# Placing and splitting the composed weights: one full-size split on GpSimd instead of three pieces on VectorE

## Chip, core and metric

The kernel runs on one core of one Trainium2 chip. The metric is the device time of one execution in microseconds, lower is better. The engines are called by their short names: PE (TensorE, matmuls), ACT (ScalarE), DVE (VectorE), POOL (GpSimd), SP (its queue issues DMAs). Each engine runs its own instructions in program order and waits on semaphores for the others.

## What is computed

There are 64 samples `x[b]` of 64 channels by 1024 positions, and 64 style vectors of 128. Four blocks run one after another, each with a residual sum:

```
for k in range(4):  x = x + cond_k(x, style)
cond_k: for i, typ in ('same', 'upsample', 'same', 'downsample'):
    s      = style @ mod_w[i].T + mod_b[i]                 # one scale per sample and input channel
    weight = SCALE * w[i] * s[:, None, :, None]            # own weights for each sample, 64 x 64 x 3
    weight = weight * rsqrt(sum(weight**2, (2, 3)) + 1e-8)[:, :, None, None]
    x      = conv(x, weight) + bias                        # up: stride-2 transposed, then a blur
                                                           # down: a blur first, then stride 2
```

The result has to be close to a float32 computation, so the kernel splits every matmul operand into a rounded part ("high", type fp32r) and the rest ("low") and adds three products, high by high, low by high and high by low.

## The kernel before

**Layout.** Even and odd positions of a sample lie on the two halves of the 128 partitions, so one sample is a tile of 128 by 513. `C` is 64.

**Work of a sample.** The first layer is `conv0` (6 matmuls of 512 columns): PE writes `z` to PSUM, ACT rounds it to `zh` (L471), DVE takes the rest `zl` (L637). Layers two to four with their blurs are composed into one filter `G` for each sample, and `convg` (12 matmuls) applies it; DVE adds the result to X (`xnew`, L647). ACT and DVE split X into `xh` (L462) and `xl` (L631) for the next `conv0`. The few positions at the ends, where the composed filter doesn't hold, go through small "edge" stages with PE, DVE and POOL.

**The composed filter.** It is made for four samples at a time, a quad `q` (`QS` = 4): `v_products(q)` on PE, the scaling `vf` on DVE (L657), the split into `vh` on ACT and `vl` on DVE (L662, L663), then `g_products(q)` on PE, whose result lies in PSUM as 4 taps of 64 columns on each partition half and each sample. `gscale` (DVE, L673) copies it to `gp`, 128 by 1024, multiplied by a table. `convg` wants 8 taps with every second one shifted by a partition half. So for each half quad `h` (two samples), ACT's `ghi` makes `gh` in three instructions (L500 the straight taps, L501 and L502 the taps moved to the other partition half), and DVE's `glo` makes `gl` in three: the difference (L679) and two copies within `gl` to the other half (L682, L683).

**Order.** All five engines run the same loop `for n in range(-6, 256)`, one iteration a sample, 8 samples a step (`GS`), 32 steps. A line says at which iteration a piece of work is due:

```
def g_at(n):                      # the quad whose g_products is due in iteration n: n = 4q - 4
    q, i = divmod(n + G_LEAD, QS)
    return q if i == 0 and 0 <= q < NQ else None
```

`v_at` is the same with a lead of 6, so `v_products(q)` ends PE's iteration 4q - 6, and the split of V on DVE (`vlo`) is in DVE's iteration 4q - 5. PE's iteration is `conv0(n+1)`, setup matmuls, `g_products`, edge stages, `convg(n)`, `v_products`. DVE's is `xlo(n+2)`, `xnew(n-1)`, `zlo(n+1)`, `vlo`, setup, edge, `vfull`, `glo`, `gscale`. ACT's is `xhi(n+2)`, `zhi(n+1)`, `ghi`, `vhi`, setup, `w3hi`. POOL's is the end of a sample (`finish`, the last block alone), edge stages, `w3lo`, `w3s` (the scaled third-layer weights, L782, L788, L789). "Setup" makes the tables and split weights of the next block; its stages lie in the 16 iterations of steps 0 and 1, 2 and 3, and 4 and 5, `SPLIT_W` and `R_TAP1` in the seventh of them, `SPLIT_R` in the eleventh.

`gp` is one buffer. PE's `v_products(q+1)` waits until `gp` of quad q is read out of PSUM (`pe.wait_ge(s["gp"], q)`), because both products share two PSUM banks. `gh` and `gl` have three buffers each.

Of the kernel before, what the change touches and what calls it, by code (L numbers as in the profile page):

```python
# [7 lines left out]
F32 = mybir.dt.float32  # L8
F32R = mybir.dt.float32r
ALU = mybir.AluOpType  # L10
# [14 lines left out]
QS = 4  # L25
# [32 lines left out]
def build(nc, x, pack, taps, w3in, small, out):  # L58
    ctx = ExitStack()
    with ctx:  # L60
        def sb(name, shape, dt=F32):
            return ctx.enter_context(nc.sbuf_tensor(name, shape, dt))
# [41 lines left out]
        vl = sb("vl", [128, 2, QS, C], F32R)  # L104
        gp = sb("gp", [128, QS, 4, C])
        gh = [sb(f"gh{i}", [128, QS // 2, 8, C], F32R) for i in range(3)]
# [14 lines left out]
        def xcols(lo, n):  # L121
# [30 lines left out]
            "xb", "oed",  # L152
            "w3q", "w3h", "w3l", "V", "vf", "vh", "vl", "G", "gp", "gh", "ghs", "glr", "gl",

# [95 lines left out]
        def _(pe):  # L250
# [68 lines left out]
            def convg(n):  # L319
                q, i, b = n // QS, n % QS, n % 2  # L320
                pe.wait_ge(s["zlo"], n + 1)
                if i % 2 == 0:
                    pe.wait_ge(s["ghs"], 2 * q + 1 + i // 2)
                    pe.wait_ge(s["gl"], 2 * q + 1 + i // 2)
# [106 lines left out]
        def _(act):  # L431
# [60 lines left out]

            def ghi(h):


                act.wait_ge(s["gp"], h // 2 + 1)
                if h >= 3:
                    act.wait_ge(s["convg"], 2 * (h - 2))
                src, dst = gp[:, 2 * (h % 2):2 * (h % 2) + 2, :, :], gh[h % 3]
                act.activation(dst[:, :, 0:8:2, :], src, ACT.Copy).then_inc(s["gh"], 1)  # L500
                act.activation(dst[C:128, :, 1:8:2, :], src[0:C], ACT.Copy)  # L501
                act.activation(dst[0:C, :, 1:6:2, :], src[C:128, :, 1:4, :], ACT.Copy).then_inc(s["ghs"], 1)  # L502

            w3hi(0)
            for n in range(FIRST, NN):
                if 0 <= n + 2 < NN:
                    xhi(n + 2)
                if 0 <= n + 1 < NN:
                    zhi(n + 1)
                for half in range(2):  # L510
                    if g_at(n - 1 - half) is not None:
                        ghi(2 * g_at(n - 1 - half) + half)
                if v_at(n - 1) is not None:
# [11 lines left out]
        def _(dve):  # L525
# [95 lines left out]

            link(dve.memset(Bk[:, 0, :], 0.0))
            dve.wait_ge(s["c_small"], 16)
            for stage in (SQUARES, STYLE, R_TAP0, DEMOD, SPLIT_W, R_TAP1, NEWTON, TABLES, R_TAP2, SPLIT_R):
# [39 lines left out]

            def gscale(q):

                st, k, b, sl = where(q * QS)
                dve.wait_ge(s["G"], q + 1)
                if q >= 1:
                    dve.wait_ge(s["ghs"], 2 * q)  # L670
                pg = ps[:, VG:VG + 2, :].rearrange("p k (o s c) -> p s (k o) c", s=QS, c=C)
                t1 = tab["T1"][:, k, b:b + QS].unsqueeze(2).unsqueeze(3).broadcast_to([128, QS, 4, C])
                dve.tensor_tensor(gp[:, :, :, :], pg, t1, ALU.mult).then_inc(s["gp"], 1)  # L673

            def glo(h):

                dve.wait_ge(s["gh"], h + 1)
                dst = gl[h % 3]
                dve.tensor_tensor(dst[:, :, 0:8:2, :], gp[:, 2 * (h % 2):2 * (h % 2) + 2, :, :],  # L679
                                  gh[h % 3][:, :, 0:8:2, :].bitcast(F32), ALU.subtract).then_inc(s["glr"], 1)  # L680
                dve.wait_ge(s["glr"], h + 1)
                dve.tensor_copy(dst[C:128, :, 1:8:2, :], dst[0:C, :, 0:8:2, :].bitcast(F32))  # L682
                dve.tensor_copy(dst[0:C, :, 1:6:2, :], dst[C:128, :, 2:8:2, :].bitcast(F32)).then_inc(s["gl"], 1)  # L683

# [34 lines left out]
            for n in range(FIRST, NN):  # L719
# [11 lines left out]
                if n >= -2 and edge_at(n)[0] is not None:  # L731
                    edge(*edge_at(n))
                if v_at(n) is not None:
                    vfull(v_at(n))
                for half in range(2):
                    if g_at(n - 1 - half) is not None:
                        glo(2 * g_at(n - 1 - half) + half)
                if g_at(n) is not None:
                    gscale(g_at(n))
                if n < -2 and edge_at(n)[0] is not None:  # L740
# [5 lines left out]
        def _(pool):  # L746
            counts, open_ = {}, {}

# [19 lines left out]
            for a in (zh[0], zh[1], zl[0], zl[1]):  # L768
                link(pool.memset(a[:, :].bitcast(F32), 0.0))
            for a in gh + gl:  # L770
                link(pool.memset(a[0:C, :, 7, :].bitcast(F32), 0.0))
            sig(pool.memset(en[:, :, :, :], 0.0), "z0")
# [11 lines left out]
            def w3lo(q):  # L784
                pool.wait_ge(s["w3h"], q + 1)
                fence()
                hi = w3h[:, :, :, :].bitcast(F32)
                link(pool.tensor_tensor(w3h[C:128, 1], w3q[C:128, 1], hi[C:128, 1], ALU.subtract))  # L788
                sig(pool.tensor_tensor(w3l[:, :, :], w3q[:, 0], hi[:, 0], ALU.subtract), "w3l")  # L789

            def x_ends(st):
# [115 lines left out]
            for n in range(FIRST, NN):  # L907
# [9 lines left out]
                if n >= 0 and st + 1 < NS:  # L917
                    for at, stage in ((2, edge_x), (3, edge_z), (4, edge_u), (6, edge_s), (7, edge_o)):
                        if i == at:
                            stage(st + 1)  # L920
                if v_at(n + 1) is not None and v_at(n + 1) > 0:
                    w3lo(v_at(n + 1))
# [61 lines left out]
```

## Time and profile before

| | us |
|---|---|
| median of 3 runs (lowest, highest) | 1500.14 (1499.04, 1500.45) |
| the profiled execution | 1500.14 |
| its span, first to last instruction | 1498.2 |
| PE busy | 1464.8 |
| DVE busy | 1027.5 |
| ACT busy | 691.5 |
| POOL busy | 477.2 |

The profile is of one execution. Its span is 1.94 us shorter than that execution's time. The busy time of an engine is the sum of its instructions; what an engine waited for stands in the view of waits, and which work set the end stands in the chain. The rest of the reading is from the timeline, which gives single instructions with their start and duration.

### The profile page before, as it was taken

The numbers are of one execution on the slowest core, as the hardware profiler recorded it, in microseconds if no ns is written. First come the engines' busy times: TensorE is split into PE (matmuls) and PEld (weight loads), VectorE is DVE, ScalarE is ACT, GpSimd is POOL, SyncE is SP. The second block draws the span as 40 slices with busy tenths as digits, with TensorE's granted clock in tenths as the row PEclk, the third lists the DMA queues.
The fourth block names the chain that finished last, engine by engine and source line by source line (L and its number), as shares of the span: only waits on it lengthen the run. The fifth ranks groups of instructions, "written<-read, shape, count | busy, mean of one in ns | idle before, by whom it ended". The sixth has DMA issues, their size and how long they took to land.

```text
span 1498.2 us, 22888 instructions
## 1 busy us (share of the span) xinstructions
PE 1464.8 (98%) x7980; PEld 1208.7 (81%) x7980; DVE 1027.5 (69%) x1780; ACT 691.5 (46%) x1110; POOL 477.2 (32%) x1148
## 2 busy tenths in 40 slices
PE   3999999999999999999999999999999999999998
PEld 3788888888888888888888888888888888888886
DVE  6687888876666666666666666666666666666664
ACT  2444435445544444445554444444555444444454
POOL 2233232333323332223342223233333233223330
PEclk9799999999999999999999999999999999999999
DMA  5000000003320000001331000000232000000011
GB/s 195 1 1 1 1 1 1 1 15 85 85 57 0 1 1 1 1 1 29 85 92 22 1 1 1 1 1 1 57 94 62 1 1 1 1 1 1 1 43 71
DMA packets 19217, 38.16 MB, mean 25 GB/s; under 512 B 1824, under 2 KB 1824, under 8 KB 19104
## 3 DMA queue, kind: packets, MB, share of 16 engines
q1 hardware_dynamic: 18816, 35.95, 8.9%
q8 instruction: 65, 1.06, 0.3%
q10 hardware_dynamic: 288, 0.75, 0.1%
q14 instruction: 48, 0.39, 0.1%
HBM read 19.88 MB, written 16.81 MB: 24 GB/s over the span
## 4 chain that ended last, share of the span: by engine, by line
PE 97%; DVE 1%; DMA 0%; POOL 0%; ACT 0%; issue 0%; SPq 0%; DVEq 0%; POOLq 0%; ACTq 0%
PE ps L297 30%; PE ps L299 28%; PE ps L298 28%; PE ps L303 3%; PE ps L304 3%; PE ps L399 1%; PE ps L407 1%; PE ps L383 1%; PE ps L391 1%; PE ps L256 1%; PE ps L392 0%; PE ps L393 0%; DMA tp<-taps_in 0%; DVE gl L679 0%; DVE vf L657 0%; DVE X L563 0%
## 5 line engine op out<-in xcount | busy, mean ns | idle before, releaser
L471 ACT ACTIVATE zh<-ps,t_bx 128x512 fp32r<-128x512 f32 x256 | 176.4, 689 | 749.6 <-PE ps L299 749.6
L297 PE MATMUL ps<-zh,gh 128*128 128x512 f32 x1024 | 417.2, 407 | 0.0
L299 PE MATMUL ps<-zh,gl 128*128 128x512 f32 x1024 | 404.5, 395 | 0.0
L298 PE MATMUL ps<-zl,gh 128*128 128x512 f32 x1024 | 404.4, 395 | 0.0
L637 DVE SCALAR_TENSOR_TENSOR zl<-ps,t_bx,zh 128x512 fp32r<-128x512 f32 x256 | 190.9, 746 | 93.0 <-ACT zh L471 91.1
L631 DVE SCALAR_TENSOR_TENSOR xl<-X,t_S,xh 128x513 fp32r<-128x513 f32 x256 | 198.7, 776 | 56.1 <-ACT xh L462 53.8
L297 PEld LDWEIGHTS ps<-zh,gh 128*128 128x128 f32 x1024 | 192.7, 188 | 49.2
L299 PEld LDWEIGHTS ps<-zh,gl 128*128 128x128 f32 x1024 | 193.6, 189 | 46.3
L647 DVE SCALAR_TENSOR_TENSOR X<-ps,t_D,X 128x511 f32<-128x511 f32 x256 | 190.4, 744 | 55.1 <-PE ps L299 54.7
L298 PEld LDWEIGHTS ps<-zl,gh 128*128 128x128 f32 x1024 | 193.8, 189 | 40.4
L297 PE MATMUL ps<-xh,w0h 128*128 128x512 f32 x512 | 207.1, 404 | 4.7 <-DVE xl L631 4.7
L299 PE MATMUL ps<-xh,w0l 128*128 128x512 f32 x512 | 203.4, 397 | 0.0
L298 PE MATMUL ps<-xl,w0h 128*128 128x512 f32 x512 | 203.2, 397 | 0.0
L462 ACT ACTIVATE xh<-X,t_S 128x513 fp32r<-128x513 f32 x256 | 183.2, 716 | 1.2
L657 DVE TENSOR_TENSOR vf<-ps,t_E 128x768 f32<-128x768 f32 x64 | 61.2, 957 | 138.2 <-PE ps L304 138.2
L788 POOL TENSOR_TENSOR w3h<-w3q,w3h 64x256 fp32r<-64x256 f32 x64 | 47.3, 740 | 311.9 <-ACT w3h L485 311.7
L297 PEld LDWEIGHTS ps<-xh,w0h 128*128 128x128 f32 x512 | 96.5, 188 | 24.7 <-DVE xl L631 5.0
L299 PEld LDWEIGHTS ps<-xh,w0l 128*128 128x128 f32 x512 | 96.6, 189 | 23.8
L298 PEld LDWEIGHTS ps<-xl,w0h 128*128 128x128 f32 x512 | 96.9, 189 | 18.5
L297 PE MATMUL ps<-vh,rh 128*128 128x256 f32 x384 | 109.5, 285 | 2.2 <-DVE vl L663 2.2
L298 PE MATMUL ps<-vl,rh 128*128 128x256 f32 x384 | 109.5, 285 | 0.0
L299 PE MATMUL ps<-vh,rl 128*128 128x256 f32 x384 | 109.4, 285 | 0.0
(138 smaller groups left out, 2168.0 us busy)
## 6 DMA issues: line engine op xcount, KB each, us to landing
X<-x_in SPq DMA_DIRECT2D x32, 513.0 KB, 5.3
out_x<-X SPq DMA_DIRECT2D x64, 256.5 KB, 4.0
pk<-pack_in SPq DMA_DIRECT2D x3, 480.0 KB, 12.5
tp<-taps_in SPq DMA_DIRECT2D x4, 192.0 KB, 12.1
pk<-pack_in ACTq DMA_DIRECT2D x1, 480.0 KB, 3.8
w3f<-w_in ACTq DMA_DIRECT2D x1, 256.0 KB, 4.6
misc<-small_in SPq DMA_DIRECT2D x1, 58.5 KB, 3.2
```

The costliest lines, as they stand in the source:

```text
L297: pe.matmul(out_ap, ah, bh, start=first, stop=False, skip_group_check=True)
L298: pe.matmul(out_ap, ah, bl, start=False, stop=False, skip_group_check=True)
L299: return pe.matmul(out_ap, al, bh, start=False, stop=last, skip_group_check=True)
L303: pe.matmul(out_ap, ah, b, start=first, stop=False, skip_group_check=True)
L304: return pe.matmul(out_ap, al, b, start=False, stop=last, skip_group_check=True)
L462: act.activation(xh[n % 2][:, 0:XW], X[:, sl, :], ACT.Copy, scale=tab["S0"][:, k, b:b + 1]) \
L471: act.activation(zh[n % 2][:, ZPAD:ZPAD + M], ps[:, ZP + n % 2, :], IDENT, bias=tab["bx"][:, k, b:b + 1]).then_inc(s["zhi"], 1)
L631: dve.scalar_tensor_tensor(xl[n % 2][:, 0:XW], X[:, sl, :], tab["S0"][:, k, b:b + 1], xh[n % 2][:, 0:XW].bitcast(F32), ALU.mult, ALU.subtr ...
L637: dve.scalar_tensor_tensor(zl[n % 2][:, ZPAD:ZPAD + M], ps[:, ZP + n % 2, :], tab["bx"][:, k, b:b + 1], zh[n % 2][:, ZPAD:ZPAD + M].bitcas ...
L647: dve.scalar_tensor_tensor(X[:, sl, 1:M], ps[:, OP + n % 2, 1:M], tab["D3"][:, k, b:b + 1], X[:, sl, 1:M], ALU.mult, ALU.add).then_inc(s[" ...
L657: dve.tensor_tensor(vf[:, :, :, :], pv, e, ALU.mult).then_inc(s["vf"], 1)
L788: link(pool.tensor_tensor(w3h[C:128, 1], w3q[C:128, 1], hi[C:128, 1], ALU.subtract))
```

## The change

The scaled weights are put straight into the 8-tap layout when they leave PSUM. `gp` becomes 128 by 2048 and is zeroed once at the start by DVE (POOL's six memsets of `gh` and `gl` go). DVE's `gplace` does the scaling and placing in four instructions of 64 partitions, two (`part` 0) in iteration 4q - 4 and two (`part` 1) in 4q - 3. ACT's `ghi` then rounds a whole half quad with one 128 by 1024 instruction, both halves in iteration 4q - 2 (before, the first was in 4q - 3). The low part is one 128 by 1024 subtraction for each half, and it is issued on POOL in iteration 4q - 2, ahead of `w3lo` and `w3s` and behind the edge stages; for the first quad alone DVE does it (`glo0`). The signal `gp`, and with it the wait of `v_products`, comes from `part` 1. The semaphores `ghs` and `glr` go.

```diff
-        gp = sb("gp", [128, QS, 4, C])
+        gp = sb("gp", [128, QS, 8, C])
@@ PE convg
                 if i % 2 == 0:
-                    pe.wait_ge(s["ghs"], 2 * q + 1 + i // 2)
                     pe.wait_ge(s["gl"], 2 * q + 1 + i // 2)
@@ ACT
-            def ghi(h):
-                act.wait_ge(s["gp"], h // 2 + 1)
-                if h >= 3:
-                    act.wait_ge(s["convg"], 2 * (h - 2))
-                src, dst = gp[:, 2 * (h % 2):2 * (h % 2) + 2, :, :], gh[h % 3]
-                act.activation(dst[:, :, 0:8:2, :], src, ACT.Copy).then_inc(s["gh"], 1)
-                act.activation(dst[C:128, :, 1:8:2, :], src[0:C], ACT.Copy)
-                act.activation(dst[0:C, :, 1:6:2, :], src[C:128, :, 1:4, :], ACT.Copy).then_inc(s["ghs"], 1)
+            def ghi(q):
+                act.wait_ge(s["gp"], q + 1)
+                for h in (2 * q, 2 * q + 1):
+                    if h >= 3:
+                        act.wait_ge(s["convg"], 2 * (h - 2))
+                    act.activation(gh[h % 3][:, :, :, :], gp[:, 2 * (h % 2):2 * (h % 2) + 2, :, :], ACT.Copy).then_inc(s["gh"], 1)
...
-                for half in range(2):
-                    if g_at(n - 1 - half) is not None:
-                        ghi(2 * g_at(n - 1 - half) + half)
+                if g_at(n - 2) is not None:
+                    ghi(g_at(n - 2))
@@ DVE
+            dve.memset(gp[:, :, :, :], 0.0)
...
-            def gscale(q):
+            def gplace(q, part):
                 st, k, b, sl = where(q * QS)
-                dve.wait_ge(s["G"], q + 1)
-                if q >= 1:
-                    dve.wait_ge(s["ghs"], 2 * q)
+                if part == 0:
+                    dve.wait_ge(s["G"], q + 1)
+                    if q >= 1:
+                        dve.wait_ge(s["gl"], 2 * q)
                 pg = ps[:, VG:VG + 2, :].rearrange("p k (o s c) -> p s (k o) c", s=QS, c=C)
-                t1 = tab["T1"][:, k, b:b + QS].unsqueeze(2).unsqueeze(3).broadcast_to([128, QS, 4, C])
-                dve.tensor_tensor(gp[:, :, :, :], pg, t1, ALU.mult).then_inc(s["gp"], 1)
-
-            def glo(h):
-                dve.wait_ge(s["gh"], h + 1)
-                dst = gl[h % 3]
-                dve.tensor_tensor(dst[:, :, 0:8:2, :], gp[:, 2 * (h % 2):2 * (h % 2) + 2, :, :],
-                                  gh[h % 3][:, :, 0:8:2, :].bitcast(F32), ALU.subtract).then_inc(s["glr"], 1)
-                dve.wait_ge(s["glr"], h + 1)
-                dve.tensor_copy(dst[C:128, :, 1:8:2, :], dst[0:C, :, 0:8:2, :].bitcast(F32))
-                dve.tensor_copy(dst[0:C, :, 1:6:2, :], dst[C:128, :, 2:8:2, :].bitcast(F32)).then_inc(s["gl"], 1)
+                for row in (0, 1):
+                    if part == 0:
+                        src, dst = pg[0:C], gp[row * C:row * C + C, :, row:8:2, :]
+                        t1, ns = tab["T1"][0:C, k, b:b + QS], 4
+                    else:
+                        src, dst = pg[C:128, :, 1:4], gp[row * C:row * C + C, :, 1 + row:6 + row:2, :]
+                        t1, ns = tab["T1"][C:128, k, b:b + QS], 3
+                    t1 = t1.unsqueeze(2).unsqueeze(3).broadcast_to([C, QS, ns, C])
+                    ins = dve.tensor_tensor(dst, src, t1, ALU.mult)
+                if part == 1:
+                    ins.then_inc(s["gp"], 1)
+
+            def glo0():
+                for h in range(2):
+                    dve.wait_ge(s["gh"], h + 1)
+                    dve.tensor_tensor(gl[h][:, :, :, :], gp[:, 2 * h:2 * h + 2, :, :], gh[h][:, :, :, :].bitcast(F32),
+                                      ALU.subtract).then_inc(s["gl"], 1)
...
+                if n == -2:
+                    glo0()
                 if v_at(n) is not None:
                     vfull(v_at(n))
-                for half in range(2):
-                    if g_at(n - 1 - half) is not None:
-                        glo(2 * g_at(n - 1 - half) + half)
-                if g_at(n) is not None:
-                    gscale(g_at(n))
+                for part in range(2):
+                    if g_at(n - part) is not None:
+                        gplace(g_at(n - part), part)
@@ POOL
-            for a in gh + gl:
-                link(pool.memset(a[0:C, :, 7, :].bitcast(F32), 0.0))
...
+            def glo(q):
+                if q == 0:
+                    return
+                for h in (2 * q, 2 * q + 1):
+                    pool.wait_ge(s["gh"], h + 1)
+                    sig(pool.tensor_tensor(gl[h % 3][:, :, :, :], gp[:, 2 * (h % 2):2 * (h % 2) + 2, :, :],
+                                           gh[h % 3][:, :, :, :].bitcast(F32),
+                                           ALU.subtract), "gl")
...
+                if g_at(n - 2) is not None:
+                    glo(g_at(n - 2))
                 if v_at(n + 1) is not None and v_at(n + 1) > 0:
                     w3lo(v_at(n + 1))
```

## Rows read from the trace of the kernel before

**Rows 1.** The page: busy time of each engine
```profile
PE 1464.8 (98%) x7980; PEld 1208.7 (81%) x7980; DVE 1027.5 (69%) x1780; ACT 691.5 (46%) x1110; POOL 477.2 (32%) x1148
```

**Rows 2.** The page: the chain that ended last, shares by engine
```profile
PE 97%; DVE 1%; DMA 0%; POOL 0%; ACT 0%; issue 0%; SPq 0%; DVEq 0%; POOLq 0%; ACTq 0%
```

**Rows 3.** Groups by line: busy us, mean ns, idle before
```profile
L679 DVE TENSOR_TENSOR gl<-gp,gh 128x512 fp32r<-128x512 f32 x128 | 88.3, 690 | 0.7 <-ACT gh L500 0.6
L673 DVE TENSOR_TENSOR gp<-ps,t_T 128x1024 f32<-128x1024 f32 x64 | 77.8, 1216 | 41.7 <-PE ps L304 41.5
...
L682 DVE CAST gl<-gl 64x512 fp32r<-64x512 f32 x128 | 55.4, 433 | 4.4
L683 DVE CAST gl<-gl 64x384 fp32r<-64x384 f32 x128 | 49.8, 389 | 1.7
...
L491 ACT ACTIVATE vh<-vf 128x768 fp32r<-128x768 f32 x64 | 53.5, 836 | 9.1 <-DVE vf L657 9.1
```

**Rows 4.** Single lines of DVE: duration ns minimum/median/maximum
```profile
L631 DVE SCALAR_TENSOR_TENSOR xl<-X,t_S,xh x256: 736/754/1122, 38.1 to 1480.8; 128x513 fp32r<-128x513 f32 x128
...
L637 DVE SCALAR_TENSOR_TENSOR zl<-ps,t_bx,zh x256: 732/745/754, 48.6 to 1488.0; 128x512 fp32r<-128x512 f32 x128
```

**Rows 5.** Timeline, 110 to 113 us: start and duration in us
```profile
110.82 0.81 DVE L683 CAST gl<-gl 64x384 fp32r<-64x384 f32 x1
...
111.66 1.12 DVE L631 SCALAR_TENSOR_TENSOR xl<-X,t_S,xh 128x513 fp32r<-128x513 f32 x1
...
110.63 0.78 POOL L788 TENSOR_TENSOR w3h<-w3q,w3h 64x256 fp32r<-64x256 f32 x1 [5.30 <-ACT w3h L485]
...
111.48 0.74 POOL L789 TENSOR_TENSOR w3l<-w3q,w3h 128x256 fp32r<-128x256 f32 x1
```

**Rows 6.** Timeline of POOL: tensor_tensor of 24 and 256 elements
```profile
525.65 0.23 POOL L813 TENSOR_TENSOR xe<-X,Bk 64x24 f32<-64x24 f32 x1
...
21.89 0.72 POOL L789 TENSOR_TENSOR w3l<-w3q,w3h 128x256 fp32r<-128x256 f32 x1
```

**Rows 7.** Timeline, iterations 2 to 4 of an ordinary step: ACT, PE
```profile
524.76 0.69 ACT L471 ACTIVATE zh<-ps,t_bx 128x512 fp32r<-128x512 f32 x1 [0.53 <-PE ps L299]
...
534.91 0.28 PE L297 MATMUL ps<-vh,rh 128*128 128x256 f32 x1
```

**Rows 8.** Timeline, iterations 6 to 8 of that step: POOL, DVE, PE
```profile
551.06 0.46 POOL L841 TENSOR_TENSOR ve<-b 64x40 f32<-64x40 f32 x2
...
552.11 0.96 DVE L657 TENSOR_TENSOR vf<-ps,t_E 128x768 f32<-128x768 f32 x1 [3.05 <-PE ps L304]
...
554.52 0.76 DVE L631 SCALAR_TENSOR_TENSOR xl<-X,t_S,xh 128x513 fp32r<-128x513 f32 x1
...
557.06 0.69 DVE L663 TENSOR_TENSOR vl<-vf,vh 128x512 fp32r<-128x512 f32 x1
...
558.32 0.28 PE L297 MATMUL ps<-vh,rh 128*128 128x256 f32 x1
```

**Rows 9.** Timeline, iterations 10 to 12, with SPLIT_R
```profile
112.29 0.69 ACT L471 ACTIVATE zh<-ps,t_bx 128x512 fp32r<-128x512 f32 x1 [1.22 <-PE ps L299]
...
114.01 0.55 DVE L601 CAST rh<-X 128x448 fp32r<-128x448 f32 x1
...
116.81 0.95 DVE L657 TENSOR_TENSOR vf<-ps,t_E 128x768 f32<-128x768 f32 x1
...
122.50 0.38 PE L297 MATMUL ps<-vh,rh 128*128 128x256 f32 x1
```

**Rows 10.** Timeline, iterations 6 to 8, with SPLIT_W
```profile
96.27 0.46 POOL L841 TENSOR_TENSOR ve<-b 64x40 f32<-64x40 f32 x2
...
98.63 0.42 DVE L662 TENSOR_TENSOR vh<-vf,vh 64x256 fp32r<-64x256 f32 x1
...
100.12 0.28 PE L297 MATMUL ps<-vh,rh 128*128 128x256 f32 x1
```

**Rows 11.** Timeline of PE, the start: the second conv0
```profile
48.71 0.79 PE L297 MATMUL ps<-xh,w0h 128*128 128x512 f32 x1 [2.03 <-DVE xl L631]
```

More of the change, by code:

```diff
@@ L152, in build @@
             "xb", "oed",
-            "w3q", "w3h", "w3l", "V", "vf", "vh", "vl", "G", "gp", "gh", "ghs", "glr", "gl",
+            "w3q", "w3h", "w3l", "V", "vf", "vh", "vl", "G", "gp", "gh", "gl",
             "xe", "zE", "zv", "ze", "uE", "uv", "ye", "sE", "sv", "ve", "oE", "ov", "en",
@@ L746, in _ @@
         def _(pool):
-            counts, open_ = {}, {}
+            counts, open_ = {"gl": 2}, {}
             def sig(ins, name="chp", by=1):
```

## Prediction

> **What bounds the kernel now.** I read the page's busy times first: PE is busy 1464.8 of 1498.2 us, DVE 1027.5, ACT 691.5, POOL 477.2 [rows 1]. A busy PE alone proves little, so the chain comes next: 97% of the span is PE, one matmul group after the other, and DVE has 1% [rows 2]. From about 54 us on the kernel is a row of matmuls without holes. So work saved on DVE or ACT is worth nothing by itself, and work moved to POOL costs nothing by itself. What can move the time is (a) the start, where PE waits for the others, and (b) a handoff to PE that now comes just in time and would come late. For (b) I went along one step of 8 samples in the timeline and looked at which DVE result is ready how long before PE's matmul that reads it. The tightest handoff of a step is `vl` (L663) to `g_products`, twice a step: `vl` ends at 557.06 + 0.69 = 557.75 and the first matmul is at 558.32 [rows 8], 0.57 us later. It is tight because `vlo` stands fourth in DVE's iteration 4q - 5, behind `xlo`, `xnew` and `zlo`, and those stand behind `glo` and `vfull` of the iteration before. And that is the place where the change works: it takes `glo` out of DVE there and puts a long POOL instruction beside it.
>
> **The parts and their price.**
>
> *Busy times.* DVE loses per quad 1.216 + 2 x (0.690 + 0.433 + 0.389) = 4.24 us [rows 3]. It gains two instructions of 64x1024 and two of 64x768 out of PSUM. The rows have both sizes on 128 partitions, 1.216 for 1024 [rows 3] and 0.96 for 768 [rows 8]; I take the same for 64 partitions. So 2 x 1.22 + 2 x 0.96 = 4.36 us: DVE's total stays, but 1.51 us leave each of the iterations 4q - 3 and 4q - 2, and +1.2 and +1.9 come to 4q - 4 and 4q - 3. ACT goes from three instructions a half quad to one of 1024; the 768 one takes 0.836 [rows 3], so at most 1.11, I take 1.05. ACT has half its time free; price 0. The removed `ghs` wait: price 0. The new, later `gp` signal (one iteration, about 4 us, later) is what `v_products(q+1)` waits for. That product ends where `vf` starts, and DVE, which had `part` 1 in the iteration before, has stood idle for it for 3.05 us [rows 8]: price 0, cover about 3 us, and v_products would be late if DVE fell behind by more. The `gp` memset of 2048 lies before 6 us, where DVE waits for its first table.
>
> *The new POOL instruction.* No row has 1024 elements with two inputs from SBUF on POOL. Fixed part and slope from 0.23 us for 24 and 0.72 us for 256 elements [rows 6]: 2.11 ns an element, so 0.72 + 768 x 2.11 ns = 2.34 us. From above, four times 0.72: 2.88 us. From below, DVE's own 1.22 for that size [rows 3]. I take 2.34, as L789 is the same operation with the same kinds of operands; call it g. POOL gets 126 of them, +295 us, and is then near 52% busy: no bound. Their place is behind the edge stages, so no edge stage of the same iteration waits, and the next (ze, oe) begin 4 us or more later.
>
> By the Trainium skill, "GPSIMD Engine Reference", section 3, a two-input fp32 pass of 2048 elements is 4497 ns on GpSimd, and section 4 advises against elementwise work there. That would make my g an estimated 2.25, and the sum below 1.1 us smaller.
>
> *What the new instruction does to DVE.* Here is the point. `zl` reads one operand from PSUM, and all its 256 durations lie within 732 to 754 ns. `xl` reads both from SBUF and goes up to 1122 [rows 4]. The long ones stand beside POOL work: the `gl` cast with a mean of 0.389 [rows 3] takes 0.81 while POOL's L788 runs to 111.41, and the next `xl` takes 1.12 while L789 runs to 112.22: it ends 0.56 after it [rows 5]. So a DVE instruction with two SBUF inputs (`xl`, `vlo`, `rdl`) or a cast from SBUF to SBUF stands still until POOL's instruction ends and then needs 0.55 us (`xl`, `vl`) or 0.25 (the small ones). `gplace`, `vf`, `xnew`, `zlo` have one SBUF operand and don't wait. Today POOL's instructions are 0.2 to 1.0 us; the new ones are 2.3, in pairs.
>
> *Ordinary step, first half.* `gh` of the first half is ready 0.69 + 1.05 after `zh` starts at 524.76 [rows 7]: 526.5. POOL: 526.5 to 528.85 to 531.2. DVE reaches `xlo` at about 529.6, stands until 531.2 and ends at 531.75. From the start of `xl` to the end of `vl` are 557.75 - 554.52 = 3.23 us [rows 8], and this `xl` is as one that began at 531.0, so `vl` ends 534.2, before 534.91 [rows 7]: 0.7 us spare. Price 0.
>
> *Second half.* POOL is free at 551.06 + 0.46 = 551.5 [rows 8]; first subtraction to 553.9. `xlo` follows `vf` at 552.11 + 0.87 = 552.98, waits since then and gets in at 553.9, ends 554.45. Second subtraction, 2.34 from there less about 0.1 of its start that overlaps the wait, to 556.7. `vlo` begins at 555.8, waits, ends at 556.7 + 0.25 + 0.65 = 557.6, against 558.32. Price 0, spare 0.7. Both halves hold for g up to about 2.7.
>
> *Step with `SPLIT_R` (three times).* DVE's L601 is at 114.01; without `glo` ahead it starts some 0.35 earlier. POOL's first subtraction starts at 112.29 + 1.75 = 114.05 [rows 9], in the middle of casts and two-input subtractions of L601 to L606. The chain: POOL to 116.4; the cast L603 to 116.65; POOL's second to 118.9 (it was waiting, as L789 was behind the cast in [rows 5], and got the turn there before `xl`); the rest of SPLIT_R, 116.81 - 114.01 - 0.85 = 1.95 us, to 120.75. From `vf`'s start to `vl`'s end are 557.75 - 552.11 = 5.64 us [rows 8], the same here (116.81 + 5.64 = 122.45, PE follows at 122.50 with nothing spare), now without `glo`'s 1.54: 124.85, less some 0.1 for overlap. `vl` ends at about 124.7, and PE's 122.50 [rows 9] becomes 124.75. Price 2.2 us each. If DVE keeps the turn between its instructions, SPLIT_R ends at 118.5 and the price is 1.2.
>
> *Step with `SPLIT_W` (three times).* Here DVE is late with the edge stage, POOL's edge work ends at 96.27 + 0.46 = 96.73 [rows 10]. After the change some 0.55 earlier, since `gl` casts and `gl` subtraction no longer stand in its way: 96.15. First subtraction to 98.5. `xlo` is through by then; `vlo`, which began at 98.63 [rows 10] and now would at about 96.9, waits: its first instruction to 98.75. Then the second subtraction, waiting, to 100.9, and `vl` to 101.4. PE's 100.12 [rows 10] becomes 101.5. Price 1.35 each, or 0 if DVE's second instruction gets in first.
>
> *The start.* Two `gplace` parts (4.4 us) stand where `gscale` (1.2) and the first `glo` (2.3) stood, and POOL's `w3q`, then `xh`, wait behind them: first `conv0` 0.9 us later. Then the second `glo`, 1.45 us between `vf` and `xl` in front of the second `conv0` at 48.71 [rows 11], is gone, `glo0` costs some 0.6 ahead of `vf`: second `conv0` at about 48.5. Price -0.2, bounds -1 and +1.
>
> *Sum.* 3 x 2.2 + 3 x 1.35 - 0.2 = +10.5 us. Span 1498.2 + 10.5 = 1508.7, and 1.94 more around it: 1510.6 us. The profiled execution's time equals the median, so this is the forecast for the median as well: 1511, likeliest case's own range 1506 to 1515.
>
> **Rivals.**
>
> 1. *Nothing is late.* g is 2 or less and DVE keeps its turn, or the six setup places have slack that I don't see: the time stays within 3 us, 1500 to 1503. For it: ordinary steps have 0.7 us to spare in my walk, and so may the others. Against: the standing still of [rows 4, 5], and the handoff in [rows 9] that has no slack at all.
> 2. *DVE keeps its turn* between its own instructions, g as above: 3 x 1.2 + 0 - 0.2 = +3.4: 1503.5.
> 3. *Every step stalls.* At g = 2.88 `vl` comes 1.1 later than in my walk, 0.4 us past the spare 0.7, in some 58 ordinary half steps: +23, and the setup places grow by about 1 each: 1500.1 + 10.5 + 6 + 23 = 1540. Or POOL's second subtraction starts right behind the first and `xl`, though waiting, misses the gap: in the second halves `xl` ends at 556.8, `vl` at 559.2, 1 us late, 29 times: 1540 too. It decides from g = 2.7.
> 4. *Faster.* The start gains more than 3 us, as less stands between `vf` and `conv0`. PE has nothing else to gain: its matmuls stay the same in number and size. About 1496.
>
> **How the numbers follow.** Chances: the forecast 0.47, rival 2 0.10, rival 1 0.25, rival 3 0.14, rival 4 0.04. The range of 1499 to 1530 leaves out the bulk of rival 3 and rival 4. A difference under 0.2% (3 us) can't be told from none here: faster 0.04, same 0.25, slower 0.71.
>
> **What would show it.** In the profile after: L673's successors at 1.22 and 0.96 us; ACT's `gh` at 1.05; POOL's subtraction with a shortest duration of 2.3; `xl` with a median above 0.76 and a tail to 2 us and more, `zl` unchanged at 0.75; `vl` to `g_products` spare in ordinary steps and PE waiting for DVE `vl` in six places of the first 330 us, 1.3 to 2.2 us each; nothing after. Wrong would be: PE waits in every step (rival 3), none at all (rival 1), PE waiting for POOL's `gl`, or a fall of the clock granted to PE behind one of the new stalls, which would cost more than the stall.

## The result, and the profile after

| | before | after |
|---|---|---|
| median (lowest, highest) | 1499.59 (1496.82, 1500.45), 4 runs | 1535.98 (1534.34, 1536.25), 4 runs |
| span of the profiled execution | 1498.2 | 1532.4 |

The changed kernel is slower: ratio 1.0244, 95% interval 1.0226 to 1.0262. The forecast was 1511 with a range of 1499 to 1530. The direction held, the size didn't: +36 us where +10.5 was forecast, and the time lies outside the range. It is close to rival 3, which had a chance of 0.14. The two profiled executions differ by 34.2 us in span, and the account below is of these.

The page first: the busy line, the chain's shares, and four groups (busy us, mean ns, idle before).

```profile
PE 1471.7 (96%) x7980; PEld 1203.0 (79%) x7980; DVE 1204.6 (79%) x1591; ACT 585.8 (38%) x854; POOL 755.2 (49%) x1268
...
PE 79%; DVE 16%; issue 4%; POOL 1%; DMA 0%; ACT 0%; SPq 0%; POOLq 0%; DVEq 0%; ACTq 0%
...
L626 DVE SCALAR_TENSOR_TENSOR xl<-X,t_S,xh 128x513 fp32r<-128x513 f32 x256 | 329.8, 1288 | 6.2 <-ACT xh L461 3.2
...
L797 POOL TENSOR_TENSOR gl<-gp,gh 128x1024 fp32r<-128x1024 f32 x126 | 300.5, 2406 | 35.3 <-ACT gh L497 35.3
...
L677 DVE TENSOR_TENSOR gp<-ps,t_T 64x1024 f32<-64x1024 f32 (+1 forms) x256 | 278.3, 1087 | 37.7 <-PE ps L304 33.9
...
L497 ACT ACTIVATE gh<-gp 128x1024 fp32r<-128x1024 f32 x128 | 127.7, 1049 | 0.0
```

PE's busy time has hardly moved and its share of the chain is 79% instead of 97% [rows 2]; DVE has 16%, and by line the largest DVE part is `xl`. `xl` is the same instruction with the same operands as before, yet its mean is 1.288, where the longest of all was 1.122 and the median 0.754 [rows 4]. The new instructions themselves cost what was worked out: ACT's `gh` 1.049 (1.05), DVE's `gplace` 278.3 us in all (64 x 4.36 = 279), POOL's subtraction 2.406 (2.34).

The view of waits shows which handoff to PE is late (us in total, times, longest):

```profile
PE ps L297 <- DVE vl L658: 23.1, 35, 2.2
...
PE ps L297 <- DVE xl L626: 6.2, 4, 1.8
```

And three lines by themselves (duration ns minimum/median/maximum):

```profile
L797 POOL TENSOR_TENSOR gl<-gp,gh x126: 2373/2397/2868, 66.0 to 1509.1; 128x1024 fp32r<-128x1024 f32 x126
...
L626 DVE SCALAR_TENSOR_TENSOR xl<-X,t_S,xh x256: 735/755/3479, 38.5 to 1515.3; 128x513 fp32r<-128x513 f32 x128
...
L632 DVE SCALAR_TENSOR_TENSOR zl<-ps,t_bx,zh x256: 732/750/756, 46.9 to 1522.5; 128x512 fp32r<-128x512 f32 x128
```

`zl` (L632) reads one operand from PSUM and stays at 0.75 us as in [rows 4]. `xl` reads both from SBUF; its longest is 3.479, where it was 1.122. A DVE instruction that stands still for POOL doesn't show as idle time in the profile. It shows as a longer duration, and so as a busier DVE: 1204.6 us instead of 1027.5 [rows 1]. Experiment 2 below has the same DVE instructions without the stalls beside these subtractions and 1078.4, so some 126 us of this busy time are standing still.

Now the ordinary step, second half, in the timeline (start, duration): the counterpart of [rows 8].

```profile
569.36 0.46 POOL L851 TENSOR_TENSOR ve<-b 64x40 f32<-64x40 f32 x2
...
569.78 4.75 POOL L797 TENSOR_TENSOR gl<-gp,gh 128x1024 fp32r<-128x1024 f32 x2
...
570.77 0.96 DVE L652 TENSOR_TENSOR vf<-ps,t_E 128x768 f32<-128x768 f32 x1 [3.14 <-PE ps L304]
...
571.64 3.44 DVE L626 SCALAR_TENSOR_TENSOR xl<-X,t_S,xh 128x513 fp32r<-128x513 f32 x1
...
576.43 0.42 DVE L657 TENSOR_TENSOR vh<-vf,vh 64x256 fp32r<-64x256 f32 x1
...
576.87 0.69 DVE L658 TENSOR_TENSOR vl<-vf,vh 128x512 fp32r<-128x512 f32 x1
...
577.62 0.39 PE L297 MATMUL ps<-vh,rh 128*128 128x256 f32 x1 [0.47 <-DVE vl L658]
```

The two subtractions run from 569.78 to 574.53. `xl` starts right after `vf` at 571.64, in the middle of the first. It doesn't get in when the first ends at 572.1. It ends at 575.08, 0.55 us after the second. `vl` then ends at 577.56 and PE's `g_products` starts at 577.62, its record saying that it had stood 0.47 us for `vl`. Before, that handoff had 0.57 us to spare.

The same in the setup places, first the one with `SPLIT_W` (counterpart of [rows 10]), then the one with `SPLIT_R` ([rows 9]):

```profile
95.77 4.73 POOL L797 TENSOR_TENSOR gl<-gp,gh 128x1024 fp32r<-128x1024 f32 x2
...
96.42 4.36 DVE L657 TENSOR_TENSOR vh<-vf,vh 64x256 fp32r<-64x256 f32 x1
...
101.54 0.39 PE L297 MATMUL ps<-vh,rh 128*128 128x256 f32 x1 [1.72 <-DVE vl L658]
...
115.53 4.90 POOL L797 TENSOR_TENSOR gl<-gp,gh 128x1024 fp32r<-128x1024 f32 x2 [2.05 <-ACT gh L497]
...
116.27 1.92 DVE L595 CAST rh<-X 128x448 fp32r<-128x448 f32 x1
...
118.23 2.42 DVE L597 CAST rd<-X 64x384 fp32r<-64x384 f32 x1
...
124.17 0.50 PE L297 MATMUL ps<-xh,w0h 128*128 128x512 f32 x1 [1.45 <-DVE xl L626]
...
126.64 0.39 PE L297 MATMUL ps<-vh,rh 128*128 128x256 f32 x1 [0.79 <-DVE vl L658]
```

In the first place `vh` (L657), which takes 0.42 in the ordinary step, takes 4.36: it too waits for both. In the second the cast L595 waits for the first subtraction, gets its turn there, and the cast L597 waits for the second.

The distance from one quad's first `g_products` matmul to the next one's, read from PE's timeline, gives the whole account (us; the setup places come three times, at the quads 2 to 6, 6 to 10 and 10 to 14):

| stretch | before | after | difference |
|---|---|---|---|
| start, to quad 2 | 75.69 | 75.22 | -0.5 |
| quad 2 to 3 (SPLIT_W), three times | 24.43 | 26.32 | +1.9 each |
| quad 3 to 4 (SPLIT_R), three times | 22.38 | 25.10 | +2.7 each |
| quad 4 to 6 and 8 to 10 | 46.77 | 47.51 | +0.7 each |
| quad 12 to 14 | 45.14 | 45.92 | +0.8 |
| quad 14 to 62, 24 ordinary steps | 1080.80 | 1098.91 | +18.1, 0.75 a step |
| quad 62 to the end | | | +0.5 |

The setup rows add up to 16.1 us, and the sum is 34.2, the difference of the spans.

### The profile page after: what moved, and what is told of

Same layout as the page of the kernel before. It is cut to its first block, busy times and chain, and to the rows that moved or that the text cites. A ratio compares the mean times of both kernels' runs of the same rounds, so it can differ in the third digit from the quotient of the medians.

```text
span 1532.4 us, 22401 instructions
## 1 busy us (share of the span) xinstructions
PE 1471.7 (96%) x7980; PEld 1203.0 (79%) x7980; DVE 1204.6 (79%) x1591; ACT 585.8 (38%) x854; POOL 755.2 (49%) x1268
## 4 chain that ended last, share of the span: by engine, by line
PE 79%; DVE 16%; issue 4%; POOL 1%; DMA 0%; ACT 0%; SPq 0%; POOLq 0%; DVEq 0%; ACTq 0%
PE ps L297 25%; PE ps L299 23%; PE ps L298 23%; DVE xl L626 7%; PE ps L303 2%; PE ps L304 2%; DVE zl L632 2%; DVE vh L657 2%; DVE vl L658 2%; DVE X L642 1%; PE ps L398 1%; PE ps L382 1%; PE ps L390 1%; PE ps L256 0%; DVE gp L677 0%
## 5 line engine op out<-in xcount | busy, mean ns | idle before, releaser
L626 DVE SCALAR_TENSOR_TENSOR xl<-X,t_S,xh 128x513 fp32r<-128x513 f32 x256 | 329.8, 1288 | 6.2 <-ACT xh L461 3.2
L797 POOL TENSOR_TENSOR gl<-gp,gh 128x1024 fp32r<-128x1024 f32 x126 | 300.5, 2406 | 35.3 <-ACT gh L497 35.3
L677 DVE TENSOR_TENSOR gp<-ps,t_T 64x1024 f32<-64x1024 f32 (+1 forms) x256 | 278.3, 1087 | 37.7 <-PE ps L304 33.9
L632 DVE SCALAR_TENSOR_TENSOR zl<-ps,t_bx,zh 128x512 fp32r<-128x512 f32 x256 | 191.0, 746 | 44.5 <-ACT zh L470 41.4
L789 POOL TENSOR_TENSOR w3h<-w3q,w3h 64x256 fp32r<-64x256 f32 x64 | 47.3, 740 | 209.7 <-ACT w3h L484 209.5
L297 PE MATMUL ps<-vh,rh 128*128 128x256 f32 x384 | 112.5, 293 | 23.1 <-DVE vl L658 23.1
L497 ACT ACTIVATE gh<-gp 128x1024 fp32r<-128x1024 f32 x128 | 127.7, 1049 | 0.0
```

Of the source, the lines that this page charges most:

```text
L297: pe.matmul(out_ap, ah, bh, start=first, stop=False, skip_group_check=True)
L497: act.activation(gh[h % 3][:, :, :, :], gp[:, 2 * (h % 2):2 * (h % 2) + 2, :, :], ACT.Copy).then_inc(s["gh"], 1)
L626: dve.scalar_tensor_tensor(xl[n % 2][:, 0:XW], X[:, sl, :], tab["S0"][:, k, b:b + 1], xh[n % 2][:, 0:XW].bitcast(F32), ALU.mult, ALU.subtr ...
L632: dve.scalar_tensor_tensor(zl[n % 2][:, ZPAD:ZPAD + M], ps[:, ZP + n % 2, :], tab["bx"][:, k, b:b + 1], zh[n % 2][:, ZPAD:ZPAD + M].bitcas ...
L677: ins = dve.tensor_tensor(dst, src, t1, ALU.mult)
L797: sig(pool.tensor_tensor(gl[h % 3][:, :, :, :], gp[:, 2 * (h % 2):2 * (h % 2) + 2, :, :], gh[h % 3][:, :, :, :].bitcast(F32), ALU.subtract ...
```

## The experiments

Two theories stood at first. **Port**: DVE instructions with two SBUF inputs stand still while POOL's long instruction reads SBUF, and in the ordinary steps they miss their turn between the two subtractions. **Dependence**: PE or the others are late because of POOL's load, the later `gp`, or the new layout. The expectations give the theories letters, and say with each what it is. Times are medians; ratios are against the kernel before on the same chip.

**1. A wait between the two subtractions.**

```diff
                     sig(pool.tensor_tensor(gl[h % 3][:, :, :, :], ..., ALU.subtract), "gl")
+                    if h % 2 == 0:
+                        fence()
```

> The changed kernel, with one addition: POOL waits for the end of a quad's first subtraction before it issues the second. Theory A (a waiting DVE instruction misses its turn only because POOL's second subtraction follows without any gap): xl gets in between the two, its longest duration falls from 3.48 us to about 2.5 or less, PE's 0.72 us wait for vl at the end of every second half quad of the ordinary steps goes away (about 27 times), and the time is 1536 - 19 = 1517, or down to 1510 if the six setup places gain too. Theory B (POOL's instruction always has precedence, with or without a gap): xl still waits for both, time 1536. Theory C (two subtractions of 2.4 us are too long wherever DVE's turn comes, as vlo is held up by the second one): xl is shorter but vl ends as late as now, 1530 to 1536.

Measured: 1513.73, ratio 1.0094 (1.0080 to 1.0108). The step is 45.03 us again, as before the change; PE waits for `vl` 7 times instead of 35. Timeline of the ordinary second half:

```profile
564.13 2.40 POOL L797 TENSOR_TENSOR gl<-gp,gh 128x1024 fp32r<-128x1024 f32 x1
...
566.01 1.07 DVE L626 SCALAR_TENSOR_TENSOR xl<-X,t_S,xh 128x513 fp32r<-128x513 f32 x1
...
566.76 2.60 POOL L797 TENSOR_TENSOR gl<-gp,gh 128x1024 fp32r<-128x1024 f32 x1 [0.23 <-POOL gl L797]
...
568.43 1.20 DVE L657 TENSOR_TENSOR vh<-vf,vh 64x256 fp32r<-64x256 f32 x1
```

`xl` waits until the first subtraction ends at 566.53 and ends itself at 567.08; the second, issued at 566.76, waits for it (2.60 instead of 2.40). `vh` then waits for the second. `vl` is in time. That was the walk of the prediction, and with one wait it comes true. Of the 36 us, 22 are gone; the setup places still cost 1.7 to 1.8 (`SPLIT_W`) and 2.8 us (`SPLIT_R`) each. With `SPLIT_W` `vh` now waits for the first subtraction alone, and `vl` for the second: the interval is 26.13 to 26.21 instead of 26.32, so the missed turn was worth at most 0.2 us there. Theory A holds; B and C fall.

**2. POOL only writes at the same place.** It leaves out the low part of the composed weights.

```diff
-                    sig(pool.tensor_tensor(gl[h % 3][:, :, :, :], ..., ALU.subtract), "gl")
+                    link(pool.memset(gl[h % 3][:, :, :, :].bitcast(F32), 0.0))
+                    sig(pool.memset(gl[h % 3][:, :, :, :].bitcast(F32), 0.0), "gl")
```

> The changed kernel, with each of POOL's subtractions (2.4 us, two reads from SBUF and one write) replaced by two memsets of gl of the same size that only write (about 2.1 us together); it leaves out the low part of the composed weights. POOL's place in the order and its load stay nearly the same. Theory A (DVE's instructions with two SBUF inputs stand still while POOL reads SBUF): no long xl any more, 1498 to 1502. Theory B (PE waits because POOL delivers gl or its later work too late, or POOL's load in general): 1525 or more, with xl as long as in the changed kernel or with waits of PE on POOL.

Measured: 1500.54, ratio 1.0013 (1.0004 to 1.0022). The memsets are shorter than foreseen in sum with their gaps, 4.0 us for a quad instead of 4.8, but `xl` runs right through one with its ordinary 0.75:

```profile
573.36 0.96 POOL L797 MEMSET gl<- 128x1024 f32 x1
...
574.57 0.75 DVE L626 SCALAR_TENSOR_TENSOR xl<-X,t_S,xh 128x513 fp32r<-128x513 f32 x1
...
574.44 0.95 POOL L798 MEMSET gl<- 128x1024 f32 x1
```

All stalls beside POOL's two instructions are gone, and the distances of ordinary and setup steps are within 0.1 us of those before, with POOL's order, the late `gp`, `gplace`, the new layout and the single `gh` left as they are. `xl` still takes 1.53 once a step, beside POOL's multiplication for `w3q` (L783, 1.03 us), and that costs PE nothing. `vl` is ready 2.1 us before `g_products`, where 0.57 and 0.51 were to spare before: without `glo`, `vl` comes earlier as intended, but nothing on PE's path needs it. So the dependence theory falls. The Trainium skill, "SBUF — State Buffer", "Who interferes with whom", says that a VectorE instruction with two SBUF inputs contends with a GpSimd instruction that reads SBUF, not with one that only writes it; this pair of runs agrees (1535.98 against 1500.54).

**3. The new layout with the subtraction on DVE.**

```diff
+                for half in range(2):
+                    g = g_at(n - 2 - half)
+                    if g is not None and 1 <= g < DVE_QUADS:
+                        glo_dve(2 * g + half)
```

`DVE_QUADS` is 64, and POOL's `glo` returns at once for `q < DVE_QUADS`.

> The changed kernel with the full-size subtraction of every quad on DVE (first half in iteration 4q-2, second in 4q-1) and none on POOL: the new layout, gplace and ACT's single rounding alone. Theory A (the new layout costs nothing, all of the loss is POOL beside DVE): 1498 to 1501, no wait of PE after the start. Theory B (gplace's later signal or DVE's 4.3 us in two iterations cost something too): 1505 or more, with PE waiting for xl, zl or gp.

Measured: 1505.12, ratio 1.0037 (1.0024 to 1.0050). Theory A's number missed; theory B's came, but not by a wait for `xl`, `zl` or `gp`. Ordinary steps are 45.03 us, so there the layout and DVE's four subtractions a step (4 x 1.21 = 4.9 us) are free. Of the 5.7 us that the span grew, 1.5 are in the start (second `g_products` at 52.96 instead of 51.43) and 3.7 in the three places with `SPLIT_W` (quad 2 to 3 takes 25.67 instead of 24.43). There PE waits for POOL's `ve`:

```profile
97.36 2.33 POOL L855 TENSOR_TENSOR b<-se 64x56 f32<-64x56 f32 x2
...
97.44 1.21 DVE L691 TENSOR_TENSOR gl<-gp,gh 128x1024 fp32r<-128x1024 f32 x1
...
98.57 0.74 DVE L627 SCALAR_TENSOR_TENSOR xl<-X,t_S,xh 128x513 fp32r<-128x513 f32 x1
...
100.69 0.68 PE L407 MATMUL ps<-ve,tp 64*64 64x32 f32 x12 [1.06 <-POOL ve L861]
```

The edge values come out of DVE late, because DVE has setup work and the subtractions of the quad before. And then the roles are turned round: POOL's first L855, which takes 0.30 elsewhere, takes 2.09 and ends at 99.45, 0.14 after two DVE instructions with two SBUF inputs that follow each other directly (`gl`, `xl`). So the one that waits can be DVE or POOL.

**4. DVE subtracts for the first 14 quads, POOL behind them.** The edit is that of experiment 3 with `DVE_QUADS` 14.

> The changed kernel with the subtraction on DVE for the first 14 quads (the seven steps in which a next block's tables are made, or next to them) and on POOL from then on. Theory A (of the 36 us some 16 arise in these steps and some 19 in the ordinary ones behind them): 1518 to 1521, step time 45.75 us later on and no waits of PE before 340 us. Theory B (the stalls behind are a consequence of the early ones, as the engines get out of step there): close to 1500.

Measured: 1524.22, ratio 1.0164 (1.0148 to 1.0179). Behind quad 14 a step takes 45.78 us at once, though all engines came out of the setup steps in time; PE waits for `vl` 26 times. The ordinary stalls are no aftermath of the early ones. The time is 3 us over theory A's range; the quads 2 to 3 take 25.67 here too, so it is the cost of DVE's subtractions found in experiment 3.

**5. Each mechanism avoided in its own place.** POOL subtracts with the wait of experiment 1, DVE for the quads 2, 3, 6, 7, 10 and 11 (`DVE_QUADS` here).

```diff
+                    if g in DVE_QUADS:
+                        glo_dve(2 * g + half)
```

> POOL's subtractions with the wait between the two, as in the first experiment, for all quads but six: the quads 2, 3, 6, 7, 10 and 11, whose subtraction would stand beside SPLIT_W, R_TAP1 and SPLIT_R, are subtracted on DVE. Theory A (each of the two mechanisms is local: the missed turn in the ordinary steps, and DVE's setup instructions held up by POOL in these six places; DVE's own 2.4 us do no harm there as long as the quad before is on POOL): 1499 to 1502, all steps as long as before. Theory B (the setup steps stall whatever engine subtracts, since DVE is full there): 1504 to 1510, with PE waiting for ve or vl in the steps 0 to 5.

Measured: 1501.80, ratio 1.0015 (1.0006 to 1.0023). Quad 2 to 3 takes 24.43, quad 3 to 4 22.54, a step 45.03. Theory A holds: the loss of the change is the sum of the missed turn in the ordinary steps and of DVE's held-up setup work in six places. It doesn't beat the kernel before; nothing else was left to gain on PE.

**6 and 7. Four instructions of 128 by 512, without and with waits between them.**

```diff
-                    sig(pool.tensor_tensor(gl[h % 3][:, :, :, :], ...), "gl")
+                    for j in range(2):
+                        ins = pool.tensor_tensor(gl[h % 3][:, j, :, :], gp[:, 2 * (h % 2) + j, :, :],
+                                                 gh[h % 3][:, j, :, :].bitcast(F32), ALU.subtract)
+                        sig(ins, "gl" if j else "chp")
+                        if FENCED:
+                            fence()
```

> The changed kernel with each subtraction cut into two of 128 by 512, so four instructions of about 1.2 us in a row on POOL and no wait between them. Theory A (without a gap the waiting DVE instruction gets no turn, however many boundaries there are): xl waits for all four, PE's wait for vl stays in the second halves and grows by POOL's added fixed costs, 1536 to 1542. Theory B (each end of a POOL instruction is a chance for DVE, and the long wait of the changed kernel was chance or a matter of length): 1500 to 1515.

> The same four instructions of 128 by 512, but POOL waits for the end of each before it issues the next. Theory A (a gap gives DVE its turn, and a shorter POOL instruction gives it sooner): no wait in the ordinary steps, and in the six setup places less than the 2.7 and 1.8 us of the version with one gap, as each DVE instruction waits 1.2 us at most: 1503 to 1512. Theory B (precedence is POOL's; what the first experiment changed was something else): 1536 or more.

Measured: 1545.18 without waits, ratio 1.0306 (1.0291 to 1.0321), and 1508.72 with them, ratio 1.0060 (1.0046 to 1.0074). Without waits the second halves look like this (the POOL row is three of the four merged; the last starts at 580.28 and ends at 581.57):

```profile
576.50 3.80 POOL L799 TENSOR_TENSOR gl<-gp,gh 128x512 fp32r<-128x512 f32 x3
...
578.37 3.74 DVE L627 SCALAR_TENSOR_TENSOR xl<-X,t_S,xh 128x513 fp32r<-128x513 f32 x1
```

`xl` starts waiting at 578.37 in the second of the four, and is passed over at the ends at 579.0 and 580.3. It ends at 582.1. The `SPLIT_W` places are alike: `vh` takes 4.64 us and is passed over three times. A step takes 46.08 us, 0.29 more than with the two, and the time is 3 us over theory A's range. With waits the longest duration of `xl` is 1.83 and the step 45.03 us. So far theory A. But in the first halves of the same version it did get in at a boundary without a gap, between the third and the fourth:

```profile
555.03 1.19 DVE L627 SCALAR_TENSOR_TENSOR xl<-X,t_S,xh 128x513 fp32r<-128x513 f32 x1
...
555.62 1.74 POOL L799 TENSOR_TENSOR gl<-gp,gh 128x512 fp32r<-128x512 f32 x1
```

`xl` ends at 556.2, before the fourth, which is stretched from 1.29 to 1.74. "No gap, no turn" isn't the whole rule. The first halves differ in that POOL's run of instructions begins after a wait (for `gh`), while in the second halves it follows on the edge instructions without a pause. In the changed kernel's `SPLIT_R` places, where the cast L595 got in, POOL had waited for `gh` as well. So it had at its last quad: the pair starts at 1506.76 after 5.77 us of waiting for `gh`, and an `xl` that starts at 1508.80 in the first subtraction ends at 1509.73, before the second, which takes 2.87. So in the changed kernel itself a two-input instruction gets in where a wait goes ahead.

**8. The two subtractions in different iterations.**

```diff
-                if g_at(n - 2) is not None:
-                    glo(g_at(n - 2))
+                for half in range(2):
+                    if g_at(n - 2 - half) is not None:
+                        glo(g_at(n - 2 - half), half)
```

> The changed kernel with a quad's second subtraction one iteration later on POOL (4q-1, behind the edge stage that is due there), so never two in a row. Theory A (the loss of the ordinary steps is the pair without a gap): step time 45.03 us, as before, and xl never longer than about 3.1 us; in the steps with SPLIT_R one subtraction fewer beside the casts: 1504 to 1512. Theory B (the second subtraction only moves the trouble to the next vlo or xlo): 1520 or more, with PE waiting for vl or xl in every step.

Measured: 1505.30, ratio 1.0034 (1.0022 to 1.0046). Ordinary steps 45.03; quad 2 to 3 25.10, quad 3 to 4 23.15: one subtraction beside the setup work costs 0.7 and 0.8 us where two cost 1.9 and 2.7. Theory A holds.

**9. A wait ahead of the pair, none within it.** This was made for what experiment 6 left.

```diff
+                fence()
                 for h in (2 * q, 2 * q + 1):
                     pool.wait_ge(s["gh"], h + 1)
```

> The changed kernel with one wait more on POOL, ahead of the first subtraction of a quad (for the end of the edge instructions before it), and none between the two. In the versions so far DVE's waiting instruction was passed over where the pair followed on POOL's edge work without a pause, and got its turn at the boundary in the places where the run of POOL instructions had begun after an idle time. Theory A (only a gap right in front of the second instruction lets DVE in): xl in the second halves waits for both as in the changed kernel, step time 45.75 us, time 1534 to 1538. Theory B (what counts is whether POOL's run of instructions began after a wait): xl waits for the first only, step time 45.03, 1512 to 1516.

Measured: 1517.21, ratio 1.0105 (1.0088 to 1.0122). The step is 45.03 us and `xl` waits for the first subtraction alone, although the two still follow each other without a gap:

```profile
569.02 5.21 POOL L798 TENSOR_TENSOR gl<-gp,gh 128x1024 fp32r<-128x1024 f32 x2
...
570.73 1.24 DVE L626 SCALAR_TENSOR_TENSOR xl<-X,t_S,xh 128x513 fp32r<-128x513 f32 x1
...
573.31 1.20 DVE L657 TENSOR_TENSOR vh<-vf,vh 64x256 fp32r<-64x256 f32 x1
```

The pair's 5.21 us are 4.75 plus the part in which the second waited for `xl`. So my first theory of the missed turn (it takes a gap in front of the second) falls in this form, and theory B holds: DVE's waiting instruction is passed over where POOL's run of instructions began without a wait. In the `SPLIT_W` places `vh` waits for the first alone too (2.19 us), and the interval is 26.21. The time is 1 us above theory B's range, and the profiled execution has something else in it: quad 12 to 13 takes 25.97 instead of 23.51, though PE waits for nobody in it. The clock granted to PE fell there from 2.4 to 1.2 GHz: it is 0.50 from 323.9 to 330.7 us, and the 256-column matmuls of `g_products` took 443 ns in the mean, where they took 299 in the changed kernel, whose clock stayed at 1.00 in this place. Ahead of the fall PE had waited 1.79 us for `xl`, up to 322.46. In the two like places before it that wait is 1.50, in the changed kernel 1.45, and there is no fall behind them. The start, too, is some 1.8 us longer, with a granted clock of 0.73 from 30 to 55 us against 0.80.

**10. The kernel before with POOL's load added.** It computes the same as before; the two added instructions write a tile that nobody reads.

```diff
+            def extra(q):
+                for h in range(2):
+                    sig(pool.tensor_tensor(scr[:, :], pk[:, 0, :], pk[:, 0, :], ALU.subtract))
+                    fence()
...
+                if g_at(n - 2) is not None:
+                    extra(g_at(n - 2))
```

> The kernel before, unchanged in all that it computes, with two useless subtractions of 128 by 960 added on POOL for every quad but the first, at the place where the changed kernel has its two (with a wait between them), from and to tiles that nobody else uses. Theory A (a long POOL instruction that reads SBUF holds up DVE's two-input instructions and casts, whatever it computes): here DVE also has glo with one two-input instruction and two casts at that place, so about 1 to 2.5 us of waiting before vl in each half, 1560 to 1620, with long L679, L682, L683 and L631. Theory B (the loss belongs to the new layout or to the dependence on POOL's gl): 1500 to 1503.

Measured: 1574.19, ratio 1.0490 (1.0474 to 1.0505). The first cast of `gl` (L683 here, before L682) and `xl` (L632 here), minimum/median/maximum:

```profile
L683 DVE CAST gl<-gl x128: 420/422/1898, 37.0 to 1546.9; 64x512 fp32r<-64x512 f32 x128
...
L632 DVE SCALAR_TENSOR_TENSOR xl<-X,t_S,xh x256: 736/753/2589, 38.1 to 1554.1; 128x513 fp32r<-128x513 f32 x128
```

The mean of the cast is 0.846 where it was 0.433 [rows 3]. Two instructions a quad that compute nothing of use, on an engine that is busy for a third of the time, cost 74 us: PE waits for `vl` 59 times, 44.9 us in all, and for `xl` 15 times, 16.2 us.

## Why the prediction was wrong

- **What bounds the kernel, and where the change acts**: right. PE's chain, the handoff `vl` to `g_products` as the tightest, no gain from the lighter ACT, no loss by the later `gp` signal (45.03 us a step in the experiments 2 and 3, which keep it).
- **Prices of the new instructions**: right. 1.049, 4.35 and 2.406 us against 1.05, 4.36 and 2.34. The estimate from the Trainium skill, "GPSIMD Engine Reference", section 3, was 2.25, and the row puts that 0.15 too low.
- **Long POOL instructions hold DVE's two-input instructions**: right, shown by experiments 2 and 10.
- **Ordinary step, first half**: right. 0.7 us spare forecast, 0.66 measured.
- **Ordinary step, second half**: this is the step that failed. It said of `xlo` that it "waits since then and gets in at 553.9, ends 554.45", between the two subtractions, and priced the half at 0. Measured: it waited for both, and each ordinary step lost 0.75 us, 18.1 over 24 of them, and 20.9 with the same loss in the quads 4 to 6, 8 to 10, 12 to 14 and at the end. Experiments 1 and 9 each put this one turn right and took the step back to 45.03. Rival 3 had named the case and priced it at 1 us, 29 times; its chance of 0.14 was too small. That its 1540 comes so close is in part luck: 29 us for 20.9 there, and 10.5 for 13.3 in the rest. What misled me was [rows 5]: there the two POOL instructions L788 and L789 have a wait between them in the code (`link`), and the new pair has none and follows other POOL work directly. I had seen the turn change hands only in places of the one kind.
- **Step with `SPLIT_W`**: forecast 1.35, measured 1.89. The same turn failed, `vh` waited for both subtractions (4.36 us) and not for one, but that explains the lesser part. The experiments 1 and 9, in which it waits for one, still lose 1.7 to 1.8. The rest is in small terms of the walk: in experiment 1 the two subtractions start 20.5 and 23.2 us after the `g_products` before and end at 25.5, and `vl` at 26.1, where the walk has 20.5, 23.1, 25.2 and 25.7.
- **Step with `SPLIT_R`**: forecast 2.2, measured 2.72. The order of turns was the forecast one; the cast started 1.2 us later than in the walk, as DVE's stage of the iteration before (L612, L613) took 0.57 and 0.75 us instead of 0.22 and 0.20, beside POOL's L789 and L790. PE lost it in two waits, 1.45 us for `xl` at `conv0` and 0.79 for `vl`, where the walk had one, for `vl`. The walk's own sum is 0.1 short: 118.9 + 1.95 is 120.85, not 120.75.
- **The start**: forecast -0.2, measured -0.5, but not in the forecast way. The second `conv0` was to come 0.2 us earlier and came 0.2 later, at 48.93. The gain arises with a higher granted clock, 0.80 from 30 to 55 us against 0.66 before, and the prediction had no term for it. Behind the new stalls of the changed kernel the clock didn't fall: it is 1.00 from 52.4 us to the last matmuls. Experiment 9 shows such a fall, which cost 2.5 us, more than the wait of 1.79 ahead of it, and the experiments 6 (205.3 to 208.7 us) and 10 (124.9 to 128.3) a shorter one each, at 0.50.
- **Sum**: 3 x (1.89 + 2.72) - 0.5 = 13.3 in the places that I had priced at 10.5, and 20.9 in the place priced at 0. (The start's -0.5 is in the 13.3.)

## What stays open

Why a wait ahead of POOL's pair changes who gets the turn within it was not shown. The runs show only the rule for these places: passed over in 28 ordinary second halves and three `SPLIT_W` places of the changed kernel, in the ordinary second halves of experiment 4 and in the second halves and `SPLIT_W` places of experiment 6, all without a wait in front; served in experiments 1, 5, 7 and 9, in the first halves of experiment 6, in the three `SPLIT_R` places and at the last quad of the changed kernel, all behind one, ahead of the pair or within it. A wait in front also moves the pair by some 0.1 us; whether the wait or this shift counts wasn't separated. Whether the fall of the clock in experiment 9 came of the wait before it isn't shown either: it happened once, in one of three like places of one execution.

## What to carry to other kernels

Before elementwise work goes to GpSimd because it is idle, look at which VectorE instructions beside it read two SBUF operands (or copy from SBUF to SBUF), and how much time the tightest handoff behind them has; here 0.57 us was all there was. If it goes there, spread it over iterations (experiment 8), or put a wait in front of it or between its parts (9, 1, 7), since a run of GpSimd instructions issued without a pause can keep VectorE waiting for all of them. Cutting it into shorter instructions without waits made it worse here (experiment 6). A turn seen to change hands in a trace counts only for places with the same waits around it.

## What the runs showed of the hardware that was not expected

- A DVE instruction that waits for POOL can be passed over at one to three ends of POOL instructions: 3.48 us for an `xl` of 0.75, 4.36 and 4.64 for a `vh` of 0.42. When it is served, `xl` ends 0.55 us after POOL's instruction, as forecast.
- Held up are not only DVE's two-input instructions and casts: L613, a multiplication by a constant of 64 elements from SBUF to SBUF, took 0.75 us instead of 0.20.
- It goes the other way too: POOL's 64 by 56 instruction of 0.30 us took 2.09 beside two DVE instructions that followed each other directly (experiment 3).
- POOL's memset of 128 by 1024, which only writes, takes 0.96 us and holds nobody up.
